# Earlier bias tables, fewer shifted copies and more dummy matmuls ahead of the first convolution of an 8-core image block

**Profiler page.** How to read it: one execution, slowest core, us unless ns; L and a number is a source line. 1 busy time by engine, 2 the same in 40 slices (tenths; PEclk the granted TensorE clock), 3 DMA queues, 4 the chain that set the end, 5 groups by cost and what they waited for, 6 DMA issues and landing times.

```text
span 95.0 us, 1417 instructions; the slowest of 8 cores (90.4 to 95.0 us)
## 1 busy us (share of the span) xinstructions
PE 83.3 (88%) x540; PEld 56.4 (59%) x540; DVE 45.8 (48%) x114; ACT 53.7 (57%) x98; POOL 19.7 (21%) x24
## 2 busy tenths in 40 slices
PE   5957199999999997998799999899999989997670
PEld 5922169954557444654599966886795655245420
DVE  1001994003879426343992009552857998534210
ACT  5027940024674257749971287836957788573950
POOL 7300650910000082000000037002904800000000
PEclk9999855699999999999999999999999999999999
DMA  2889996000000000000005990000000000000001
GB/s 39 158 248 291 320 314 244 4 7 0 0 0 3 0 0 0 7 0 0 0 3 117 242 218 5 7 0 0 0 0 0 0 0 7 0 0 0 0 0 62
DMA packets 1734, 5.45 MB, mean 57 GB/s; under 512 B 192, under 2 KB 704, under 8 KB 1728
## 3 DMA queue, kind: packets, MB, share of 16 engines
q1 hardware_dynamic: 1728, 5.37, 20.9%
HBM read 3.84 MB, written 0.15 MB: 42 GB/s over the span
## 4 chain that ended last, share of the span: by engine, by line
PE 62%; DVE 13%; ACT 9%; DMA 9%; issue 2%; SPq 1%; POOL 1%; DVEq 0%
DMA pack_q_sb<-pack_q 9%; PE ps L336 7%; PE ps L304 5%; PE ps L465 4%; PE ps L470 4%; PE ps L466 4%; PE ps L578 4%; PE ps L327 3%; PE ps L499 3%; PE ps L489 2%; DVE bc_lo L961 2%; PE ps L508 2%; DVE bc_hi L959 2%; PE ps L438 2%; PE ps L387 2%
## 5 line engine op out<-in xcount | busy, mean ns | idle before, releaser
L304 PE MATMUL ps<-idle 128*128 128x128 f32 x56 | 10.5, 355 | 1.0 <-DVE idle L797 1.0
L1053 POOL TENSOR_TENSOR yb<-xc,zs 128x576 f32<-128x576 f32 (+1 forms) x4 | 5.9, 1476 | 26.9 <-ACT zs L727 26.9
L304 PEld LDWEIGHTS ps<-idle 128*128 128x128 f32 x56 | 10.0, 266 | 1.4 <-DVE idle L797 1.0
L465 PE MATMUL ps<-x_parts,wc_hi 128*128 128x288 f32 (+1 forms) x24 | 7.3, 319 | 0.0
L466 PE MATMUL ps<-x_parts,wc_lo 128*128 128x288 f32 (+1 forms) x24 | 7.0, 306 | 0.0
L723 ACT ACTIVATE xc<-ps,pack_c_sb 128x576 f32<-128x576 f32 (+1 forms) x4 | 3.0, 762 | 6.7 <-PE ps L470 6.7
L336 PE MATMUL ps<-xb,pack_q_sb 128*32 128x288 f32 x48 | 6.6, 410 | 0.0
L336 PE MATMUL ps<-xa,pack_q_sb 128*32 128x288 f32 x48 | 6.6, 410 | 0.0
L954 DVE COPY bs<-ps 64x312 f32<-64x312 f32 (+1 forms) x3 | 1.4, 473 | 8.5 <-PE ps L489 8.4
L327 PE MATMUL ps<-pack_q_sb 73*128 73x288 f32 x6 | 3.2, 714 | 2.5 <-POOL pack_q_sb L1034 2.5
L499 PE MATMUL ps<-yb,pack_d_sb 128*128 128x288 f32 (+1 forms) x16 | 5.0, 434 | 0.1
(11 more groups left out here) (220 smaller groups left out, 195.4 us busy)
## 6 DMA issues: line engine op xcount, KB each, us to landing
x_parts<-x_parts SPq DMA_DIRECT2D x3, 338.0 KB, 4.9
pack_d_sb<-pack_d SPq DMA_DIRECT2D x1, 992.0 KB, 13.4
pack_r_sb<-pack_r SPq DMA_DIRECT2D x1, 966.5 KB, 11.2
pack_q_sb<-pack_q SPq DMA_DIRECT2D x1, 936.0 KB, 8.3
pack_c_sb<-pack_c SPq DMA_DIRECT2D x1, 373.5 KB, 13.8
x_parts<-x_parts SPq DMA_DIRECT2D x1, 337.5 KB, 6.1
x_in<-x SPq DMA_DIRECT2D x2, 144.0 KB, 4.0
pack_a_sb<-pack_a SPq DMA_DIRECT2D x1, 194.5 KB, 2.5
```

Source lines behind the costliest of these rows:

```text
L304: mm(ps[:, b, 0:P], idle[:], idle[:], start=True, stop=True)
L465: mm(here, wc_hi[:, kind, k], window(hi, kind, d, k), start=(k == 0), stop=False)
L1053: g.tensor_tensor(tiles(yb, q), tiles(xc, q), tiles(zs, q), ALU.mult).then_inc(xz_ready, 1)
```

**Starting point.**

| | us |
|---|---|
| median of 3 runs | 96.97 (96.65 to 97.02) |
| the profiled execution, its time | 96.8 |
| its span, slowest core | 95.0 |
| spans of the eight cores | 95.0, 92.5, 93.1, 90.6, 93.9, 95.0, 93.4, 90.4 |
| their mean granted TensorE clock | 0.964, 0.982, 0.982, 1.000, 0.964, 0.964, 0.982, 1.000 |
| TensorE busy in the slowest core | 83.3 (88%) |

**Reference program.**

```python
x = gelu(ln2d(conv1x1(inp, p1_w, p1_b), n1_g, n1_b))
x_cnn, attn_in = jnp.split(x, 2, axis=1)
x_cnn = gelu(dwconv3x3(x_cnn, dw_w, dw_b))
...
def attention_cc(x, channel_attn, qkv_w, qkv_b, qdw_w, qdw_b, temp):
    qkv = dwconv3x3(conv1x1(x, qkv_w, qkv_b), qdw_w, qdw_b)
    q, k, v = jnp.split(qkv, 3, axis=1)
```

**Modification.** The loads become pack_a, pack_x (the whole of x and the constants of the first norm), pack_b (the bias tables, 80 rows), pack_q (the rest), pack_r, pack_d, pack_c, on the same queue. The affine of the first norm moves from a VectorE operation into the scale and bias of the GELU. `xa` and `xb` get a pitch of 13 columns, of which the last is a zero column in `xa`, and eight copies and one memset become four copies. TensorE gets 4 dummy matmuls between the variance and the bias matmuls, and 14 instead of 12 after them. The convolutions wait for the q, k, v weights one by one.

```diff
-PACK_Q = [("bias_in", 3 * P), ("bias_dw", 3 * P), ("tap_valid", HALF), ("w_cnn", TAPS * 2 * C),
-          ("qkv_in", 3 * CH), ("qkv_dw", 3 * TAPS * 2 * C)]
+PACK_A = [("p1", P), ("center32", P), ("p1_b", 1)]
+PACK_X = [("x", PIX), ("mean32", P)] + [(v, 1) for v in A_VECS]
+PACK_B = [("bias_in", 3 * P), ("bias_dw", 3 * P), ("tap_valid", HALF)]
+PACK_Q = [("w_cnn", TAPS * 2 * C), ("qkv_in", 3 * CH), ("qkv_dw", 3 * TAPS * 2 * C)]
...
+def pack_rows(name):
+
+    return B_ROWS if name == "pack_b" else P
...
-        xa, xb = sb("xa", [P, H + 2, G]), sb("xb", [P, H + 2, G])
+        xa, xb = (sb(n, [P, H + 2, XP]) for n in ("xa", "xb"))
...
-        WARM = (6, 1, 12, 1, 4, 4)
+        WARM = (6, 1, 4, 14, 1, 4, 4)
...
-            sp.dma_start(held["pack_a"][:], packs["pack_a"]).then_inc(loaded["pack_a"], 16)
-            for c in range(2):
-                sp.dma_start(half(x_in, c), half(x, c)).then_inc(x_loaded[c], 16)
-            for n in ("pack_q", "pack_r", "pack_d", "pack_c"):
+            for n in ("pack_a", "pack_x", "pack_b", "pack_q", "pack_r", "pack_d", "pack_c"):
                 sp.dma_start(held[n][:], packs[n]).then_inc(loaded[n], 16)
...
-            for c in range(2):
-                pe.wait_ge(x_loaded[c], 16)
+            pe.wait_ge(loaded["pack_x"], 16)
+            for c in range(2):
                 mm(bank(CEN_BANKS[c]), w_p1[:, 0:P], half(x_in, c), start=True, stop=True).then_inc(cen_ready, 1)
             for c in range(2):
                 variance(LN_N1, c)
+            keep_warm(WARM[2], CONV_BANK[CNN])
 
 
             pe.wait_ge(bias_ready, 1)
             for g in (Q, K, V):
                 mm(bank(CONV_BANK[g]), w_bias[0:BIAS_ROWS, g - 1], part("tap_valid")[0:BIAS_ROWS], start=True, stop=False)
-            keep_warm(WARM[2], CONV_BANK[CNN])
+            keep_warm(WARM[3], CONV_BANK[CNN])
...
-                fn(rows_of(xb, c), grid(half(tn, c)), ACT.Gelu).then_inc(xg_ready, 1)
-
-            for c in range(2):
-                act.wait_ge(xg_ready, c + 1)
-                fn(rows_of(xa, c)[Q4[3], :, 1:G], rows_of(xb, c)[Q4[3], :, 0:G - 1], ACT.Copy).then_inc(moved, 1)
-            act.wait_ge(right_zeroed, 1)
-            fn(rows_of(xb, 0)[Q4[0], :, 0:G - 1], rows_of(xa, 0)[Q4[0], :, 1:G], ACT.Copy).then_inc(moved, 1)
+                fn(rows_of(xb, c), grid(half(tn, c)), ACT.Gelu, bias=part("n1_b"), scale=part("n1_g")).then_inc(xg_ready, 1)
+
+
+            act.wait_ge(xg_ready, 2)
+            fn(rows_of(xa)[Q4[3], :, 1:G], rows_of(xb)[Q4[3], :, 0:G - 1], ACT.Copy).then_inc(moved, 1)
...
-                                       op0=ALU.add, op1=ALU.mult).then_inc(unit_ready, 1)
-                dve.wait_ge(unit_ready, c + 1)
-                v.tensor_scalar(half(tn, c), half(tn, c), part("n1_g"), part("n1_b"), ALU.mult, ALU.add).then_inc(tn_ready, 1)
+                                       op0=ALU.add, op1=ALU.mult).then_inc(tn_ready, 1)
 
             for c in range(2):
                 dve.wait_ge(xg_ready, c + 1)
-                v.tensor_copy(rows_of(xa, c)[0:P // 2], rows_of(xb, c)[0:P // 2]).then_inc(left_ready, 1)
-                v.tensor_copy(rows_of(xa, c)[Q4[2]], rows_of(xb, c)[Q4[2]]).then_inc(xa_ready, 1)
+                v.tensor_copy(rows_of(xa, c)[0:P - C], rows_of(xb, c)[0:P - C]).then_inc(left_ready, 1)
             dve.wait_ge(left_ready, 2)
-            v.memset(rows_of(xb)[Q4[0], :, G - 1:G], 0.0).then_inc(right_zeroed, 1)
-            v.tensor_copy(rows_of(xb, 1)[Q4[0], :, 0:G - 1], rows_of(xa, 1)[Q4[0], :, 1:G]).then_inc(xb_ready, 1)
+            v.tensor_copy(rows_of(xb)[Q4[0]], xa[Q4[0], 1:1 + H, 1:XP]).then_inc(xb_ready, 1)
...
+            pool.wait_ge(loaded["pack_b"], 16)
+            g.tensor_tensor(part("bias_in"), part("bias_in"), part("bias_dw"), ALU.mult).then_inc(bias_ready, 1)
             pool.wait_ge(loaded["pack_q"], 16)
-            g.tensor_tensor(part("bias_in"), part("bias_in"), part("bias_dw"), ALU.mult).then_inc(bias_ready, 1)
```

More of the change, by code:

```diff
@@ L62 @@
 BIAS_ROWS = TILES * 2 * TAPS * TAPS + 1
-A_VECS = ["p1_b", "n1_g", "n1_b", "eps_a", "eps_b"]
+B_ROWS = 80
+A_VECS = ["n1_g", "n1_b", "eps_a", "eps_b"]
 R_VECS = ["cat_b", "n2_g", "n2_b", "f1a_b", "f1b_b", "f2_b", "dw_b", "ci_b1", "ci_b2", "pc_b", "si_b1", "si_b2", "temp"]
 C_VECS = ["ln1_g", "ln1_b", "ln2_g", "ln2_b", "b2", "conv_b", "dt_b", "D", "nrm_g", "nrm_b", "b1"]
-PACK_A = [("p1", P), ("center32", P), ("mean32", P)] + [(v, 1) for v in A_VECS]
-PACK_Q = [("bias_in", 3 * P), ("bias_dw", 3 * P), ("tap_valid", HALF), ("w_cnn", TAPS * 2 * C),
-          ("qkv_in", 3 * CH), ("qkv_dw", 3 * TAPS * 2 * C)]
+PACK_A = [("p1", P), ("center32", P), ("p1_b", 1)]
+PACK_X = [("x", PIX), ("mean32", P)] + [(v, 1) for v in A_VECS]
+PACK_B = [("bias_in", 3 * P), ("bias_dw", 3 * P), ("tap_valid", HALF)]
+PACK_Q = [("w_cnn", TAPS * 2 * C), ("qkv_in", 3 * CH), ("qkv_dw", 3 * TAPS * 2 * C)]
 PACK_R = [("si1", P), ("cat_attn", TILES * 2 * C), ("si2", P), ("pc", P), ("cat_cnn", TILES * 2 * C),
@@ L76 @@
           ("turn", P), ("turn_back", P)]
-PACKS = {"pack_a": PACK_A, "pack_q": PACK_Q, "pack_r": PACK_R, "pack_c": PACK_C, "pack_d": PACK_D}
+PACKS = {"pack_a": PACK_A, "pack_x": PACK_X, "pack_b": PACK_B, "pack_q": PACK_Q, "pack_r": PACK_R, "pack_c": PACK_C, "pack_d": PACK_D}
+def pack_rows(name):
+    return B_ROWS if name == "pack_b" else P
 def columns(pack):
@@ L91, in token_phase, with build @@
     return (1 + ph) if kind == 0 else (3, 0)[ph]
-def build(nc: bass.Bass, x, packs, out):
+def build(nc: bass.Bass, packs, out):
     ctx = ExitStack()
@@ L104, in build @@
         where = {n: columns(pack)[0] for n, pack in PACKS.items()}
-        held = {n: sb(n + "_sb", [P, columns(pack)[1]]) for n, pack in PACKS.items()}
+        held = {n: sb(n + "_sb", [pack_rows(n), columns(pack)[1]]) for n, pack in PACKS.items()}
         def part(name):
@@ L112, in part @@
             raise KeyError(name)
-        x_in = sb("x_in", [P, PIX])
-        xa, xb = sb("xa", [P, H + 2, G]), sb("xb", [P, H + 2, G])
+        x_in = part("x")
+        xa, xb = (sb(n, [P, H + 2, XP]) for n in ("xa", "xb"))
         sq, rs, tn = sb("sq", [P, PIX]), sb("rs", [P, PIX]), sb("tn", [P, PIX])
@@ L160, in rows_of @@
         def rows_of(x4, c=None):
-            return x4[:, 1:1 + H] if c is None else x4[:, 1 + HH * c:1 + HH * (c + 1)]
+            return x4[:, 1:1 + H, 0:G] if c is None else x4[:, 1 + HH * c:1 + HH * (c + 1), 0:G]
         def bank(b, n=HALF, rows=slice(0, P)):
@@ L225, in build @@
         Q4 = [slice(C * r, C * (r + 1)) for r in range(R)]
-        ZEROED = 7
-        WARM = (6, 1, 12, 1, 4, 4)
+        ZEROED = 8
+        WARM = (6, 1, 4, 14, 1, 4, 4)
         loaded = {n: sem(n + "_loaded") for n in PACKS}
-        x_loaded = [sem(f"x_loaded{c}") for c in range(2)]
         turned = [sem(f"turned{d}") for d in range(DIRS)]
@@ L234, in build @@
         stored = sem("stored")
-        (idle_ready, zeroed, xg_ready, moved, left_ready, right_zeroed, small_ready, w1g_ready, prep_ready, prep_taken,
+        (idle_ready, zeroed, xg_ready, moved, left_ready, small_ready, w1g_ready, prep_ready, prep_taken,
          cen_ready, sq_ready, var_ready) = map(sem, [
-            "idle_ready", "zeroed", "xg_ready", "moved", "left_ready", "right_zeroed", "small_ready", "w1g_ready",
+            "idle_ready", "zeroed", "xg_ready", "moved", "left_ready", "small_ready", "w1g_ready",
             "prep_ready", "prep_taken", "cen_ready", "sq_ready", "var_ready"])
-        (ln_done, rs_ready, unit_ready, tn_ready, xa_ready, xb_ready, bias_ready, qkv_ready, conv0_ready, cg_ready,
+        (ln_done, rs_ready, tn_ready, xb_ready, bias_ready, qkv_ready, conv0_ready, cg_ready,
          squares_ready, ks_ready, qs_ready) = map(sem, [
-            "ln_done", "rs_ready", "unit_ready", "tn_ready", "xa_ready", "xb_ready", "bias_ready", "qkv_ready", "conv0_ready",
+            "ln_done", "rs_ready", "tn_ready", "xb_ready", "bias_ready", "qkv_ready", "conv0_ready",
             "cg_ready", "squares_ready", "ks_ready", "qs_ready"])
@@ L336, in convolve @@
                         last = mm(bank(CONV_BANK[g], HALF, slice(C * t, C * (t + 1))), weights[:, k, a],
-                                  (xb if a else xa)[:, HH * c + k:HH * (c + 1) + k], start=(g == CNN and k == 0), stop=(k == TAPS - 1))
+                                  (xb if a else xa)[:, HH * c + k:HH * (c + 1) + k, 0:G], start=(g == CNN and k == 0), stop=(k == TAPS - 1))
                     if k == TAPS - 1:
                         last.then_inc(conv0_ready, 1)
-            pe.wait_ge(xa_ready, 2)
+            pe.wait_ge(left_ready, 2)
             pe.wait_ge(xb_ready, 1)
-            pe.wait_ge(moved, 3)
+            pe.wait_ge(moved, 1)
             pe.wait_ge(zeroed, ZEROED)
+            pe.wait_ge(loaded["pack_q"], 16)
             convolve(CNN)
-            pe.wait_ge(qkv_ready, 3)
+            pe.wait_ge(qkv_ready, 1)
             convolve(Q)
@@ L350, in _ @@
```

(26 more changed lines are left out.)

**Effect.** Run time went down by 3.0%.

The kernel after takes 93.85 us (median of 4 runs, 93.56 to 94.89) against 97.00 us before (4 runs, 96.65 to 97.44): ratio 0.970, 95% interval 0.9665 to 0.9735, so 3.15 us less.

A forecast was written before the change was run, and what follows sets the result against it. The convolution's start, set by TensorE's own queue, was taken to bound what the change can touch: 15.0 + 76.0 left after it + 1.8 above the span = 92.8 us. The prediction was 92.9 us, range 91.9 to 95.0.

The forecast's parts named there:

- the span is the start of the convolution plus 76.0 us: Whole kernel: 76.0 us remain after the convolution begins, untouched by the change; measured time stands 1.8 us above the span.
- TensorE's own queue and not the copies sets the start: Convolution start: TensorE's queue ends at 15.0 us; GELU near 12.6 and merged copies near 13.8 don't set it.
- the tables land at about 8 us and the product is done by 9: Bias tables in their own load, 0.83 MB instead of 1.42 MB: estimated at 8 us, GpSimd's product done by 9.
- the clock doesn't fall ahead of the convolution: Ahead of the bias matmuls: the idle time is gone, and with it the reason for the clock's fall.
- squares and variance end about 9.3 us: First norm, x landing at the worst at 6.83 us: centring, squares and variance end about 9.3.
- the 6.83 assumed: Landing of the joint x load: at the worst 6.83 us, as the second half of x did before.
- The later terms: TensorE after the variance: four dummy pairs end about 10.2 us, bias matmuls about 11.8, fourteen pairs take 3.3 us.
- the terms 11.8 and 3.3: Bias matmuls end about 11.8 us; fourteen dummy pairs at 0.24 us take 3.3 us; convolution start given as 15.0 us.
- the 92.8 of the sum: Whole kernel: 15.0 + 76.0 + 1.8 = 92.8 us, against 96.97.
- the 0.83: Loads: 0.83 MB ahead of and in the bias tables' own load, instead of 1.42 MB.
- the copies end about 1.2 us ahead of the dummies: Before the convolution: merged copies end near 13.8 us, the dummies at 15.0, so copies don't set the start.
- The way to a slower kernel that was named: Hole up to 2 us before x drops a core to 1.2 GHz; dummies until 19.5 us, 97.5 us; chance of slower 0.04.

The follow-up runs named there:

- the 24 added passes: Kernel before with 12 dummy matmuls (24 passes) added between the variance and the wait for the bias tables; 96.51 us median (93.78 to 96.89).

**Why the prediction was right, and which term was off.**

The main cause of the gain is shown. Before, TensorE had nothing to do for up to 3.2 us between the norm's variance and the bias matmuls, whose tables came in a large load. In six of eight cores it fell to a granted clock of 0.50 (1.2 GHz), so the dummies in front of the first convolution, and in four of the six the bias matmuls too, ran slowly, and the convolution began at up to 19.0 us. With eight dummy matmuls in that gap and four more at the start, and the tables as late as before, the kernel took 94.30 us against 96.94; with the four at the start alone it took 96.80, so the dummies in the gap are worth 2.5 us. With the tables alone in an earlier load it took 93.46 against 96.79: that shortens the gap and also starts the bias matmuls sooner. The whole change took 93.85 against 97.00. The two cores that had not fallen before gained less: their convolution began at 14.56 and 14.39 us before and at 13.18 and 13.66 after, 0.7 to 1.4 us sooner.

Step by step:

- That the span is the start of the convolution plus 76.0 us: right. After, 16.00 and 92.0 us in the slowest core, 13.18 and 89.2 in an early one; the time is 1.8 us above the slowest span, as before.
- That TensorE's own queue and not the copies sets the start: right. In the slowest core the last copy ended at 15.17 us, the dummies at 16.0. With the old eight copies and the affine back on VectorE the kernel still took 94.79 us, and its latest core began right behind its dummies at 17.27.
- That the tables land at about 8 us and the product is done by 9: right. The tables were there at 7.1 to 8.0 us in the eight cores, and the product took 1.0 us.
- That the clock doesn't fall ahead of the convolution: right in the profiled execution, where no core fell. In two of the three other runs, one and three cores have a mean clock of 0.98.
- That squares and variance end about 9.3 us in the core whose x lands last: this is the term that was mis-sized. They ended at 10.6, although x landed at 6.67, earlier than the 6.83 assumed. The prediction costed the projection at the full-speed rate; it took 2.26 us instead of 1.24, and the variance 1.88 instead of 1.24. The later terms were right: 0.9 us for four dummies, 1.5 for the bias matmuls, 3.2 for fourteen dummies. So the convolution began at 16.0 instead of 15.0, and this is most of the distance of the profiled execution's 93.78 us from 92.9. In two of the other three runs the slowest core has a mean clock of 0.98, so there the slow start is not shown to be the whole of it.
- Two slips in the working: the terms 11.8 and 3.3 add up to 15.1 and not 15.0, which gives the 92.9 forecast and not the 92.8 of the sum; and the bytes up to and with the tables before were 1.45 MB, not 1.42, in the unit in which the 0.83 is counted.
- That the copies end about 1.2 us ahead of the dummies: right in kind. They ended 0.7 to 1.3 us ahead of the convolution in all eight cores, at 15.17 us in the slowest and not at 13.8.
- The way to a slower kernel that was named, that the hole ahead of the joint load of x drops a core to 1.2 GHz and the long row of dummies runs at half speed: a slow core came, but by another mechanism and at a lower price. The late cores didn't fall from full speed: they ran at half speed from the start and had not risen ahead of that hole. The dummies at the start took 2.93 us for twelve passes, 244 ns each, where dummies at full speed take 118 (2.84 us for 24). Six cores were at full speed in their projection, and two, with holes of 0.63 and 1.42 us ahead of x, were slow until about 10 us. The length of the hole alone doesn't decide it: three cores with holes of 0.55, 0.56 and 0.81 us had a full-speed projection. With four more dummies in that hole every projection took at most 1.30 us, the slowest core's span, as the mean of four runs, fell from 92.25 to 91.33, and the time was 93.10, where the intervals of the two kernels still overlap a little. But the long row of dummies ran at full speed again, so the price was 1.3 us in the latest core (from the landing of x to the convolution it took 9.33 us, and 8.02 in the same core with the hole filled), 1.8 in the other late one, and not 4.7.

The Trainium skill, page "TensorE: Matmul & The Clock Gate", section "What's actually happening", says that "the default state is throttled, and activity releases the throttle". The traces agree: in all eight cores the first dummies take 244 ns a pass, half speed. The same page, in "Seeing it yourself", warns that the recorded events of the gate can be unreliable on this chip. That agrees too: projection passes of 687 ns stand under a clock column of 1.00, where those of another core took 406.

What the change did not need: its own dummies. In five of the eight cores GpSimd's product was ready before the variance ended, so the four dummies ahead of the bias matmuls filled no gap there and took 0.9 us; and the fourteen behind them outlast the copies by at least 0.7 us in every core. The kernel with only the tables moved, without any added dummies, took 93.46 us. An estimate from these rows is that the convolution could start up to 0.7 us sooner with fewer dummies; no run tests it, and fewer dummies could bring the fall of the clock back in some core.

Open: whether the smaller number of copies is worth some tenths. The kernel with the old data path was 0.9 us slower in the median, but three of its cores had a slow start in the profile and two of the changed kernel's.

**What to carry to other kernels.**

Look at what TensorE did in the microseconds ahead of a row of slow matmuls: here a gap behind a late load cost 2.5 us in the work after it, and dummies in the gap gave that back without moving any data. They help less where the engine hasn't risen yet: with a hole of 0.6 to 1.4 us while the first input landed, two of eight cores stayed at half speed until 10 us, and with four more dummy matmuls in that hole none did. So look at the first hole too. With eight cores the slowest one counts, and a fill that costs the early cores 0.65 us can still shorten the kernel.

**What the runs showed of the hardware that was not expected.**

- The slow start is not in the granted-clock column. Core 1 after the change has 1.00 from 6 to 10 us with projection passes of 687 ns, where core 3 has 406. The durations of equal matmuls, compared between cores, show it.
- Whether a gap brings the fall differs between cores and executions of one kernel. A gap of 1.52 us brought it in one core of the kernel with only the tables moved (dummies at 4.24 us), a gap of 2.01 us in core 3 of the kernel before did not (2.84 us), nor did one of 2.36 us in a core of the kernel with only the dummies at the start added.
- Dummies cost more where the engine is still slow: in the core with a slow start the 24 added passes took 4.35 us instead of 2.84, and its span was 95.0 us against 90.6 to 92.1 in the others.
